# Copying the third key chunk's transposed probabilities on ScalarE in place of VectorE, in a fused attention and mixture-of-experts block

### What does this kernel compute?

```python
mod = (_silu(c) @ wmod).reshape(16, 6, 1, -1)        # sa, ca, ga, sb, cb, gb
h = _layernorm(x) * (1 + ca) + sa
q, k, v = h @ W_Q, h @ W_K, h @ W_V                  # per head
scores = where(causal_mask, -1e6, q @ k.T / 8)
z = softmax(scores) @ v
x = x + ga * (z @ W_out + b_out)
h = _layernorm(x) * (1 + cb) + sb
weights = softmax(where(logits >= top2, logits, -inf)) # logits = h @ Wr + br
x = x + gb * sum_e weights[e] * (gelu(h @ W1[e] + b1[e]) @ W2[e] + b2[e])
```

### What was edited?

ACT copies unit 2 of the transposes, in a new function `evac_chunk` that counts up a semaphore of its own, `t_chunk`; DVE no longer does. The waits that counted two steps of `t_dve` per pair now count one of `t_dve` and one of `t_chunk`. On ACT the last exponentials of a body, `exponentials(b, p, 1, 2)`, now stand ahead of `h_evac`, `round_h` and `half_out`; in body 5 the new copy stands ahead of `h_evac`, and in body 6 behind `half_out`. On DVE `add_attention` in body 4 now waits for `t_chunk`.

```diff
--- before.py
+++ after.py
@@ -346,6 +346,7 @@
             q_hi = sem("q_hi")
             k_hi = sem("k_hi")
             t_act = sem("t_act")
+            t_chunk = sem("t_chunk")
             p_exp = sem("p_exp")
             v_done = sem("v_done")
             h_full = sem("h_full")
@@ -564,7 +565,7 @@
                             pe.wait_ge(s_masked, (2, 6, 8)[u])
                         if not young and u > 0:
 
-                            pe.wait_ge(t_dve, pair(2, b, p) - (3, 2)[u - 1])
+                            pe.wait_ge(t_chunk if u == 1 else t_dve, pair(1, b, p) - 1)
                         for r in UNITS[u]:
                             n = (r + 1) * P
                             at = ROW_IN_BANK[r]
@@ -593,8 +594,9 @@
 
                     def weigh_values(b, p, bank=z_bank):
 
-                        pe.wait_ge(t_dve, pair(2, b, p) + 2)
+                        pe.wait_ge(t_dve, pair(1, b, p) + 1)
                         pe.wait_ge(t_act, pair(1, b, p) + 1)
+                        pe.wait_ge(t_chunk, pair(1, b, p) + 1)
                         pe.wait_ge(v_done, 8 * b + 4 + 4 * (p // 4))
                         for c in range(NT):
                             for h in range(2):
@@ -938,6 +940,12 @@
                             act.wait_ge(z_ps, pair(1, b, p))
                         act.activation(*turned(1, first_bank), ACT.Copy).then_inc(t_act, 1)
 
+                    def evac_chunk(b, p, begin, first_bank=T_PAIR[2]):
+                        act.wait_ge(t_ps, pair(3, b, p) + T_PLACE[2])
+                        if not begin:
+                            act.wait_ge(z_ps, pair(1, b, p))
+                        act.activation(*turned(2, first_bank), ACT.Copy).then_inc(t_chunk, 1)
+
                     def exponentials(b, p, h, u, rows=None):
                         for i, r in enumerate(UNITS[u]):
                             if rows is not None and r not in rows:
@@ -1101,18 +1109,20 @@
                         put = chunk_banks(p, first, last)
                         for n, i in zip(put[1:], now[1:]):
                             values_out(b, n, i)
+                        exponentials(b, p, 1, 2)
+                        if not begin and p != 6:
+                            evac_chunk(*prev, first and p == 1)
                         if p == 5 and not last:
-                            act.wait_ge(t_dve, pair(2, *prev) + 1)
                             h_evac(b + 1, in_halves(hf[:, :]), side)
                         if p == 5 and last:
-                            act.wait_ge(t_dve, pair(2, *prev) + 1)
                             router_h_evac(0, in_halves(hf[:, :]), side)
                         if p == 6 and not last:
                             round_h(b + 1)
                             half_out(b)
                         if p == 6 and last:
                             router_round_h(0)
-                        exponentials(b, p, 1, 2)
+                        if p == 6:
+                            evac_chunk(*prev, False)
                         if not begin:
                             evac_T(*prev, first and p == 1)
                         if begin:
@@ -1129,6 +1139,7 @@
                     hidden_chunk(0, 0, 0, True)
                     hidden_chunk(0, 0, 1, True)
                     round_w(1, 6)
+                    evac_chunk(B - 1, NP - 1, False, T_PAIR_END[2])
                     evac_T(B - 1, NP - 1, False, T_PAIR_END[1])
                     hidden_chunk(0, 0, 2, True)
                     round_w(1, 7)
@@ -1479,9 +1490,8 @@
                             gate_bias()
                         if p == 2 and not first:
                             gate_attention(b - 1)
-                        if not begin:
-                            evac_T(*prev, 2, first and p == 1, T_PAIR[2])
                         if p == 4 and not first:
+                            dve.wait_ge(t_chunk, pair(1, *prev) + 1)
                             add_attention(b - 1)
                         if not begin:
                             evac_T(*prev, 0, first and p == 1, T_PAIR[0])
@@ -1493,7 +1503,6 @@
                     split_expert(1, 2)
                     rest_z(end, NP - 2, banks[:, 4, :])
                     split_expert(1, 3)
-                    evac_T(end, NP - 1, 2, False, T_PAIR_END[2])
                     evac_T(end, NP - 1, 0, False, T_PAIR_END[0])
                     weights(0)
                     for e in range(4, E):
```

### What did one profiled run look like?

How to read it: one execution, slowest core, us unless ns; L and a number is a source line. 1 busy time by engine, 2 the same in 40 slices (tenths; PEclk the granted TensorE clock), 3 DMA queues, 4 the chain that set the end, 5 groups by cost and what they waited for, 6 DMA issues and landing times.

```text
span 1892.5 us, 50829 instructions
## 1 busy us (share of the span) xinstructions
PE 1871.9 (99%) x15450; PEld 1429.8 (76%) x15450; DVE 1663.3 (88%) x4388; ACT 1534.0 (81%) x3664; POOL 729.3 (39%) x1212
## 2 busy tenths in 40 slices
PE   8999999999999999999999999999999999999999
PEld 6777777777777777777777777888888888888887
DVE  7888898898898898888898898989899889989998
ACT  6888888888888888888888988877777777777775
POOL 3445445445445445445445452222222222222221
PEclk9999999999999999999999999999999999999999
DMA  4200000000000000000000002111111111111111
GB/s 121 69 2 1 1 0 1 1 0 1 1 0 1 1 0 1 1 0 1 1 0 1 1 2 90 46 56 50 50 50 50 50 50 50 50 50 50 51 54 53
DMA packets 42622, 50.04 MB, mean 26 GB/s; under 512 B 3160, under 2 KB 24464, under 8 KB 42512
## 3 DMA queue, kind: packets, MB, share of 16 engines
q1 hardware_dynamic: 42256, 48.41, 8.0%
q0 software_dynamic: 256, 0.53, 0.1%
HBM read 44.47 MB, written 4.46 MB: 26 GB/s over the span
## 4 chain that ended last, share of the span: by engine, by line
PE 81%; ACT 8%; issue 6%; DVE 3%; POOL 0%; DVEq 0%; ACTq 0%; DMA 0%; POOLq 0%
PE banks L603 11%; PE banks L576 9%; PE banks L590 7%; PE banks L682 6%; PE banks L683 6%; PE banks L684 6%; PE banks L701 6%; PE banks L703 6%; PE banks L702 6%; ACT probs L948 5%; PE banks L523 4%; PE banks L525 3%; PE banks L524 3%; DVE probs_T L1225 2%; PE banks L625 1%
## 5 line engine op out<-in xcount | busy, mean ns | idle before, releaser
L501 POOL TENSOR_SCALAR probs<-probs,rdenom 128x512 f32<-128x512 f32 (+3 forms) x1024 | 523.5, 533 | 598.1 <-DVE rdenom L1241 598.1
L948 ACT ACTIVATE probs<-probs,neg_max 128x512 f32<-128x512 f32 (+3 forms) x1024 | 564.2, 553 | 87.5 <-DVE neg_max L1232 86.8
L1053 ACT ACTIVATE hidden<-banks,b_cols 128x512 f32<-128x512 f32 x512 | 349.6, 688 | 177.7 <-PE banks L684 177.3
L1411 DVE TENSOR_TENSOR hid_lo<-hidden,hid_hi 128x512 fp32r<-128x512 f32 x512 | 380.3, 754 | 56.8 <-ACT hid_hi L1061 41.9
L1232 DVE CUSTOM_DVE_ANT_0 probs<-banks,mask_w 128x512 f32<-128x512 f32 (+3 forms) x1024 | 427.9, 483 | 1.4 <-PE banks L576 0.6
L487 POOL TENSOR_TENSOR acc<-acc,y_w 128x512 f32<-128x512 f32 x110 | 151.4, 1376 | 462.7 <-DVE y_w L1424 461.0
L603 PE MATMUL banks<-probs_T,v_sb 128*64 128x512 f32 (+3 forms) x2048 | 303.9, 439 | 0.3 <-issue 0.3
L603 PEld LDWEIGHTS banks<-probs_T,v_sb 128*64 128x64 f32 x2048 | 136.6, 136 | 154.8 <-issue 117.6
L1225 DVE COPY probs_T<-banks 128x512 f32<-128x512 f32 (+1 forms) x256 | 235.8, 950 | 13.4 <-PE banks L590 11.1
L682 PE MATMUL banks<-h_hi,w_hi 128*128 128x512 f32 x512 | 205.8, 402 | 0.1
L590 PEld LDWEIGHTS banks<-ident,probs 64*128 64x128 f32 x5120 | 174.4, 140 | 37.5 <-issue 35.2
(11 more groups left out here) (180 smaller groups left out, 3393.2 us busy)
## 6 DMA issues: line engine op xcount, KB each, us to landing
w_rows<-w_kept SPq DMA_DIRECT2D x128, 256.0 KB, 4.5
x_all<-in_L_attn_resid_dram SPq DMA_DIRECT2D x16, 256.0 KB, 2.8
w_raw<-in_L_ffn_W_dram SPq DMA_DIRECT2D x16, 256.0 KB, 4.9
out_dram<-y_result SPq DMA_DIRECT2D x15, 256.0 KB, 2.3
v_sb<-in_L_attn_W_V_dram SPq DMA_DIRECT2D x1, 512.0 KB, 8.1
hidden<-in_L_attn_W_out_dram POOLq DMA_DIRECT2D x2, 256.0 KB, 7.5
v_sb<-in_L_attn_W_Q_dram SPq DMA_DIRECT2D x1, 448.0 KB, 5.2
v_sb<-in_L_attn_W_K_dram SPq DMA_DIRECT2D x1, 448.0 KB, 6.0
```

The lines of the kernel that those rows point to most:

```text
L501: pool.tensor_scalar(part, part, rdenom[:, p % 2, 4 * h + r:4 * h + r + 1], 1.0, ALU.mult, ALU.mult)\
L948: act.activation(part, part, ACT.Exp, bias=neg_max[:, p % 2, col:col + 1], scale=-1.0, accum_out=denom[:, p % 2, col:col + 1]).then_inc(p_ ...
L1053: act.activation(hidden[:, e % 2, c, :], banks[:, c, :], ACT.Gelu, bias=b1_cols[:, e * HC + c:e * HC + c + 1]).then_inc(hid, 1)
L1411: dve.tensor_tensor(hid_lo[:, e % 2, c, :], full, hi.bitcast(F32), ALU.subtract)\
```

### What were the times without the change?

| | |
|---|---|
| median of 3 runs | 1893.16 us (1892.86 to 1893.52) |
| profiled execution | 1894.34 us, span 1892.5 us |
| PE busy | 1871.9 us (99%) |
| DVE busy | 1663.3 us (88%) |
| ACT busy | 1534.0 us (81%) |
| POOL busy | 729.3 us (39%) |
| granted PE clock | 0.999 |
| chain that ended last | PE 81%, ACT 8%, issue 6%, DVE 3% |

### Faster or slower?

Run time went up by 1.1%.

The changed kernel took 1912.93 us, median of 4 runs (1912.81 to 1914.22), against 1893.22 us of the kernel before: 19.7 us slower; the ratio of the means is 1.0106, 95% interval 1.0093 to 1.0118. The profiled execution took 1914.22 us, with a span of 1912.4 us and a granted clock of 1.000 (0.999 before), so the clock does not explain the loss.

A forecast was written before the change was run, and what follows sets the result against it. PE was taken to bound the attention phase, its next scores needing banks 4 and 5 empty. Slips of 1.5 us per batch, some 22 us over 15 batches, less perhaps 3 us, accompanied a forecast of 1912 us, range 1899 to 1926.

The forecast's parts named there:

- The copy frees its banks 0.2 us late at the end of bodies 1 and 7: Handoff to the next body's scores: chunk copy behind ACT's last exponentials, second scores at 513.05 instead of 512.83; 0.2 us lost each.
- Bodies 1 and 4, behind those with a second v chunk: Handoffs ending bodies 0 and 3: the second v chunk gives PE more work, so only about 0.05 us is lost each.
- The serial chain in body 4: End of body 4: attention's addition waits for ACT's exponentials and chunk copy, so the second scores slip by 0.7 us.
- The norm's copy in body 5: Body 5: an exponential and the chunk copy, 0.5 us each, overfill ACT's 0.67 us idle time; norm's copy 0.3 us later.
- What DVE's relief gives back: DVE's 0.6 us less per body starts masks earlier, but ACT's added work takes its idle time; perhaps 3 us back.
- The sum: Whole attention phase: 0.4 + 0.1 + 0.7 + 0.3 = 1.5 us per batch, some 22 us over 15 batches, perhaps 3 back.
- The way to no loss: Masks 0.5 us earlier pull ACT's chain ahead, body 5's wait goes: about 1882 us; faster by over 0.2% given 0.10.

### Why the time came out as predicted, and where the terms did not

The prediction was 1912 us and the measurement 1912.93, 19.7 us over the kernel before. The main cause is where the chunk copy now stands. PE needs banks 4 and 5 empty for the second unit of the next scores. On DVE the copy began 0.38 us ahead of the next first scores where body 7 ends; on ACT it begins only when the last exponentials of the body are through, 0.33 us behind them. With the same copy on ACT, but one place earlier, ahead of those last exponentials, the kernel took 1895.58 us: 17 of 20 us depend on the place in the queue, and not on the amount of ACT's work, which was the same within 5 us.

- **The copy frees its banks 0.2 us late at the end of bodies 1 and 7: right at the handoff, but small in what follows.** PE's second unit starts 0.98 us after the first instead of 0.78, the predicted 0.2. The third unit then slips by 0.30 (1.89 instead of 1.59), since the first product after a stop takes 0.44 us instead of 0.33. Body 2 became longer by all of it, 0.31 us; body 0 by 0.16. The prediction put 0.4 on the two; they cost 0.47. Bodies 1 and 4, behind those with a second v chunk, were given 0.1 and cost 0.10: their second unit starts on time (0.78), but the weight load ahead of it waited for the copy, and the third unit starts 0.06 and 0.09 us late.
- **The serial chain in body 4, predicted at 0.7 us: right in kind, 0.86 in size.** The last exponentials, the copy, the attention's addition and the next scores stand in a line across two engines, and PE starts the second unit 1.58 us after the first instead of 0.79. This is the largest term. The prediction had the copy's end nearly right (0.66 us after the first scores, measured 0.68), but gave 0.07 us and not the measured 0.15 to the handover from there to the addition; and the third unit slips a little more than the second (2.71 us after the first scores instead of 1.84). With that one copy back on DVE the kernel took 1902.54 us; with the addition ahead of the copy, 1898.45 us. The second undoes more (14.5 us against 10), for it also starts DVE's large copy, the masks behind it and ACT's exponentials earlier.
- **The norm's copy in body 5, predicted 0.3 us later: too much.** The prediction set one exponential and the chunk copy, 1.0 us together, against 0.67 us in which ACT had idled ahead of the norm's copy. The scores behind that copy start 1.58 us after the first unit's instead of 1.46, and body 6 grew by 0.13 us. The step that missed is the reading of the idle time. The norm's copy can start about 0.1 us before the accumulator read in front of it ends, so the gap was 0.77 us (from 493.09, 0.49 us after the exponential's start, to the copy's start at 493.86). Two operations 0.49 us apart fill 0.98, and the copy came 0.19 us late (0.75 us after the first scores instead of 0.56). Part of that did not reach PE; the scores started 0.05 us after the copy's end instead of 0.13. The reordering of the exponentials ahead of it, tried alone on the kernel before, left the time at 1893.59 us.
- **What DVE's relief gives back, predicted at some 3 us: the right size, in part in another place.** In the changed kernel only body 3 became shorter, by 0.10 us, or 1.5 us over 15 batches. With the copy ahead of the last exponentials bodies 0 and 3 were shorter than before by 0.17 and 0.11, some 4 us in all. So the gain exists, but body 0's part is then hidden under its own slip. The first batch gives 1.25 us more, the larger part because its norm's copy no longer waits for DVE behind gate operations (1.60 us idle before). Which wait the steady gain in bodies 0 and 3 comes from was not isolated.
- **The sum.** Predicted 1.5 us per batch less 3 us, 19 us in all. Measured in the two profiles: 1.47 per batch with the steady gain in it, 22.6 us from the second batch on, less 2.6 us by which the first batch ended earlier. Of these, 1.25 us are the first batch's own gain, and the rest lies in the start of the one profiled execution before. So 1912 us is nearer than its terms, and that is luck in part: too little for body 4 and too much for body 5 cancelled.
- **The way to no loss** (masks 0.5 us earlier pull ACT's chain ahead and hide the slips) did not happen. The masks did move: the first one starts 1.10 us after the first scores instead of some 1.46 in bodies 0, 2 and 3, and 0.94 us earlier in body 6 (0.64 of that with the reordering alone); it stays in 1, 4 and 7 and comes 0.88 us later in body 5. But ACT's last stretch is tied to PE's v chunk: its v copy starts 1.12 us ahead of the next body's first scores before the change and 1.13 us ahead after it, however early the masks were.

The Trainium skill, "VectorE: DVE Perf Modes", section on the TRN2 errata, gives ScalarE 172 cycles plus one per element at 1.2 GHz for a copy out of PSUM; by that a copy of 512 columns is an estimated 570 ns. The rows come to about 4% more: the chunk copy has a mean of 593 ns on ACT. DVE took 684 ns for the same copy before the change, so ACT was not the slower engine for it, and the loss is no matter of the copy's duration.

The addition and the copy touch different columns of the same two banks, and still the kernel's semaphores let one wait for the other wherever they stand on two engines. The Trainium skill, "PSUM — Partial Sum Buffer", section on bank collisions, says why: two engines in one bank and one quadrant of partitions collide at any address. No run here shows a collision; what the runs show is the price of the order: body 5 grew by 0.86 us with the copy first, and by nothing with the addition first (8.48 us against 8.52).

### What carries over to other kernels?

Where an operation frees a buffer for the critical engine, cost it by when it ends in the new engine's queue and not by how busy that engine is: an engine that had been idle 19% of its time before the change still made the matrix engine wait, because its queue runs in order and its last stretch was tied to the matrix engine itself. Try such a copy ahead of the work that only the next stage needs; here that one line was worth 17 us. And look for a third operation that shares the bank: moving one of two neighbours to another engine turns their order from free into two handoffs in a row.

### What did the runs show of the hardware?

- A stop of PE costs more than the wait: after it the first pair of score products takes 0.44 us instead of 0.33, and a slip of 0.20 us at the second unit has become 0.30 at the third. That held in bodies 0 and 2 alike. In bodies 1 and 4 the second unit starts on time, its first product takes 0.39 and 0.43 us, and the third unit starts 0.06 and 0.09 us late: only the weight load ahead of it had waited.
- Such a wait can be invisible in PE's own rows. The chunk copy held up 60 weight loads for 20.7 us in all, with no idle time listed on the PE rows; in bodies 0 and 2 the distance between the starts of the first and the second unit showed it, in bodies 1 and 4 only that to the third.
- ACT and DVE start the next operation about 0.1 us before the one in front has ended (exponentials of 0.51 us stand 0.49 us apart, with an accumulator read of 0.20 us between them that overlaps both; DVE's addition starts at 484.77, and the copy of 0.68 us in front of it at 484.17), so idle time in a row is shorter than the gap that new work can fill.
